# Splitting a weighing around the scores, and blending ahead of the channel-mix projections

### What is the reference?

```python
def _L0_ffn_ref(x, W_r, W_k, W_v, mu_r, mu_k):              # channel mix
    x_prev = jnp.concatenate([jnp.zeros((B, 1, C), x.dtype), x[:, :-1, :]], axis=1)
    xr = mu_r * x + (1.0 - mu_r) * x_prev
    xk = mu_k * x + (1.0 - mu_k) * x_prev
    r = jax.nn.sigmoid(jnp.einsum('btc,dc->btd', xr, W_r))
    k_act = jnp.square(jax.nn.relu(jnp.einsum('btc,dc->btd', xk, W_k)))
    return r * jnp.einsum('btc,dc->btd', k_act, W_v)

def _L0_attn_ref(hidden_states, wq, wk, wv, wo, rel_emb):   # relative-position attention
    ...
    scores = jnp.einsum('bhqd,bhkd->bhqk', q, k) + bias      # bias = rel_emb[buckets of key - query]
    attn = jax.nn.softmax(scores, axis=-1)
    out = jnp.einsum('bhqk,bhkd->bhqd', attn, v)
    return out.transpose(0, 2, 1, 3).reshape(b, s, H * DK) @ wo

x = x + 0.5 * _L0_ffn_ref(_layernorm(x), ...)
x = x + _L0_attn_ref(_layernorm(x), ...)
x = x + 0.5 * _L0_ffn_ref(_layernorm(x), ...)
x = x + 0.5 * _L1_ffn_ref(_layernorm(x), ...)               # two local attention layers
x = x + _L1_attn_ref(_layernorm(x), ...)                    # gated recurrence
x = x + 0.5 * _L1_ffn_ref(_layernorm(x), ...)
```

### What does the change do?

In the attention a weighing is cut into two halves of 128 matmuls. A unit's order on TensorE becomes: half, four scores, half, two scores, output and the three projections, two scores. ScalarE's and VectorE's lists are reordered to go with it. In the channel mix ScalarE writes the earlier tokens times `1 - mu`, VectorE adds `mu` times the tokens, and TensorE multiplies each blend once with the plain weights; four multiplications of weights in the preparation go, and with them the tile `mix_w`. In the local layers GpSimd's list follows the slots that the other engines use.

```diff
...
         self.rope = self.sb("rope", [P, 4, NT, DK])
         self.vec = self.sb("vec", [P, NVEC + 4])
         self.small_w = self.sb("small_w", [P, 5, P])
-        self.mix_w = self.sb("mix_w", [P, 2, 2, P])
         self.near = self.sb("near", [P, 2, P])
         self.arena = self.sb("arena", [P, self.SIZE])
         self.top = 0
...
         self.valued = k.shared("mix_valued")
         self.steps = k.shared("mix_steps")
         self.done = k.shared("mix_done")
+        self.shifted, self.mixed = k.shared("mix_shifted"), k.shared("mix_mixed")
         self.gate = k.carve(B, T)
         self.kact = k.carve(B, T)
+        self.then = k.carve(2, 2, T)
+        self.blend = k.carve(2, 2, T)
 
     def base(self, count):
         return self.use * count
...
         k, nc = self.k, self.k.nc
         if self.act_first:
             self.act_first(act)
+
+        def shift(b):
+            act.wait_ge(*self.ready(b))
+            for j in range(2):
+                if b >= 2:
+                    act.wait_ge(self.mixed, self.base(2 * B) + 2 * (b - 2) + j + 1)
+                nc.scalar.activation(self.then[:, b % 2, j, :], k.y[:, b, 0:T], ACT.Copy, scale=k.vcol(C_OMR + j)).then_inc(self.shifted, 1)
+
+        shift(0)
+        shift(1)
         for b in range(B):
+            if b + 2 < B:
+                shift(b + 2)
             gate, key, value = MIX_BANKS[b % 2]
             act.wait_ge(self.projected, self.base(2 * B) + 2 * b + 1)
             nc.scalar.activation(self.gate[:, b, :], k.ps[:, gate, :], ACT.Sigmoid).then_inc(self.gated, 1)
...
 
         def project(b, j):
 
-            pe.wait_ge(*self.ready(b))
+            pe.wait_ge(self.mixed, self.base(2 * B) + 2 * b + j + 1)
             if b >= 2:
 
                 pe.wait_ge(self.gated if j == 0 else self.relued, self.base(B) + b - 1)
-            bank = k.ps[:, MIX_BANKS[b % 2][j], :]
-            nc.tensor.matmul(bank, k.mix_w[:, j, 0, :], k.y[:, b, 1:PADT], start=True, stop=False)
-            nc.tensor.matmul(bank, k.mix_w[:, j, 1, :], k.y[:, b, 0:T], start=False, stop=True).then_inc(self.projected, 1)
+            nc.tensor.matmul(k.ps[:, MIX_BANKS[b % 2][j], :], k.small_w[:, j, :], self.blend[:, b % 2, j, :],
+                             start=True, stop=True).then_inc(self.projected, 1)
 
         def value(b):
             pe.wait_ge(self.squared, self.base(B) + b + 1)
...
 
     def dve(self, dve):
         k, nc = self.k, self.k.nc
+
+        def blend(b):
+            for j in range(2):
+                dve.wait_ge(self.shifted, self.base(2 * B) + 2 * b + j + 1)
+                if b >= 2:
+                    dve.wait_ge(self.projected, self.base(2 * B) + 2 * (b - 2) + j + 1)
+                nc.vector.scalar_tensor_tensor(out=self.blend[:, b % 2, j, :], in0=k.y[:, b, 1:PADT], scalar=k.vcol(C_MUR + j),
+                                               in1=self.then[:, b % 2, j, :], op0=ALU.mult, op1=ALU.add).then_inc(self.mixed, 1)
+
+        blend(0)
+        blend(1)
         for b in range(B):
+            if b + 2 < B:
+                blend(b + 2)
             dve.wait_ge(self.gated, self.base(B) + b + 1)
             dve.wait_ge(self.valued, self.base(B) + b + 1)
             nc.vector.tensor_tensor(self.gate[:, b, :], k.ps[:, MIX_BANKS[b % 2][2], :], self.gate[:, b, :],
...
                                         start=True, stop=True)
             last.then_inc(self.v_made, 1)
 
-        def score(r):
-            u = r // 2
-            pe.wait_ge(self.q_read, u + 1)
-            pe.wait_ge(self.k_read, u + 1)
-            for i in range(4):
-                h, qt = i % 2, r % 2 * 2 + i // 2
+        def score(r, pair):
+            u, qt = r // 2, r % 2 * 2 + pair
+            if pair == 0:
+                pe.wait_ge(self.q_read, u + 1)
+                pe.wait_ge(self.k_read, u + 1)
+            for h in range(2):
+                i = 2 * pair + h
                 rows = slice(h * DK, (h + 1) * DK)
                 if r >= 1:
                     pe.wait_ge(self.biased, 4 * (r - 1) + i + 1)
                 nc.tensor.matmul(ps[:, T5_S + i, :], self.q[rows, u % 2, qt * P:(qt + 1) * P], self.kk[rows, u % 2, :],
                                  start=True, stop=True).then_inc(self.scored, 1)
 
-        def weigh(u):
-            if u >= 1:
-                pe.wait_ge(self.added, u)
-            pe.wait_ge(self.q_read, min(u + 3, self.UNITS))
-            pe.wait_ge(self.k_read, min(u + 3, self.UNITS))
-            pe.wait_ge(self.v_read, min(u + 2, self.UNITS))
-            pe.wait_ge(self.v_spread, 96 * (u + 1))
-            pe.wait_ge(self.turned, 4 * (u + 1))
-            for c in range(T // self.BLOCK):
+        def weigh(u, half):
+            blocks = T // self.BLOCK
+            if half == 0:
+                if u >= 1:
+                    pe.wait_ge(self.added, u)
+                pe.wait_ge(self.q_read, min(u + 3, self.UNITS))
+                pe.wait_ge(self.k_read, min(u + 3, self.UNITS))
+                pe.wait_ge(self.v_read, min(u + 2, self.UNITS))
+                pe.wait_ge(self.v_spread, 96 * (u + 1))
+                pe.wait_ge(self.turned, 4 * (u + 1))
+            for c in range(half * blocks // 2, (half + 1) * blocks // 2):
                 for a in range(self.GROUPS):
                     rows = slice(a * self.BLOCK, (a + 1) * self.BLOCK)
                     keys = slice(c * self.BLOCK, (c + 1) * self.BLOCK)
...
                         cols = slice(h * DK, (h + 1) * DK)
                         last = nc.tensor.matmul(ps[cols, T5_W + a, 0:P], self.v[rows, u % 2, (a - c) % self.GROUPS, c // self.GROUPS, cols],
                                                 self.pt[rows, u % 2 * 2 + h, :, keys],
-                                                start=(c == 0), stop=(c == T // self.BLOCK - 1))
-            last.then_inc(self.weighed, 1)
+                                                start=(c == 0), stop=(c == blocks - 1))
+            if half == 1:
+                last.then_inc(self.weighed, 1)
 
         def project_out(u):
             pe.wait_ge(self.ot_made, u + 1)
             nc.tensor.matmul(OUT, self.wo[:, u % PAIRS, :], self.ot, start=True, stop=True).then_inc(self.o_made, 1)
 
         for u in range(-2, self.UNITS + 1):
-            scores = 0 <= u + 1 < self.UNITS
+            scores, r = 0 <= u + 1 < self.UNITS, 2 * (u + 1)
             if u >= 1:
-                weigh(u - 1)
+                weigh(u - 1, 0)
             if scores:
-                score(2 * (u + 1))
+                score(r, 0)
+                score(r, 1)
+            if u >= 1:
+                weigh(u - 1, 1)
+            if scores:
+                score(r + 1, 0)
             if u >= 1:
                 project_out(u - 1)
             if u + 2 < self.UNITS:
...
                 k_proj(u + 2)
             if scores:
                 v_proj(u + 1)
-                score(2 * (u + 1) + 1)
+                score(r + 1, 1)
 
     def act(self, act):
         k, nc, ps = self.k, self.k.nc, self.k.ps
...
 
         for u in range(-2, self.UNITS + 1):
             scores, r = 0 <= u + 1 < self.UNITS, 2 * (u + 1)
+            if scores:
+                exp(r, 0)
+                exp(r, 1)
+                exp(r, 2)
             if u >= 1:
                 copy_out(u - 1)
             if scores:
-                exp(r, 0)
-                exp(r, 1)
+                exp(r, 3)
+                exp(r + 1, 0)
+                exp(r + 1, 1)
             if u + 2 < self.UNITS:
                 copy_q(u + 2)
-            if scores:
-                exp(r, 2)
-            if u + 2 < self.UNITS:
                 copy_k(u + 2)
             if scores:
-                exp(r, 3)
                 copy_v(u + 1)
-                for i in range(4):
-                    exp(r + 1, i)
+                exp(r + 1, 2)
+                exp(r + 1, 3)
 
     def dve(self, dve):
         k, nc, ps = self.k, self.k.nc, self.k.ps
...
             xb = k.x[:, u // PAIRS, :]
             nc.vector.tensor_tensor(xb, ps[:, T5_W, :], xb, ALU.add).then_inc(self.added, 1)
 
-        for r in range(self.ROUNDS + 3):
-            scores = r < self.ROUNDS
+        for u in range(-1, self.UNITS + 1):
+            scores, r = u + 1 < self.UNITS, 2 * (u + 1)
             if scores:
-                add_bias(r, 0)
-                add_bias(r, 1)
-            if 1 <= r <= self.ROUNDS:
-                turn(r - 1, 0)
-            if scores:
-                add_bias(r, 2)
-                add_bias(r, 3)
+                for i in range(4):
+                    add_bias(r, i)
                 invert_sums(r, 0)
-            if 1 <= r <= self.ROUNDS:
+            if 0 <= u < self.UNITS:
                 turn(r - 1, 1)
             if scores:
                 invert_sums(r, 1)
-            if r % 2 == 0 and r >= 4:
-                add_out(r // 2 - 2)
+                add_bias(r + 1, 0)
+                add_bias(r + 1, 1)
+                turn(r, 0)
```

(30 more changed lines are left out.)

### What did one profiled run look like?

One profiled execution on the slowest core, in us unless ns is written; L12 is line 12 of the kernel. 1 busy time (PEld: TensorE's weight loads), 2 busy tenths in 40 slices (PEclk: granted clock), 3 DMA queues, 4 the chain that ended last, 5 costly groups with the idle time before them and its releaser, 6 DMA issues.

```text
span 1327.9 us, 39869 instructions
## 1 busy us (share of the span) xinstructions
PE 1168.5 (88%) x15756; PEld 708.9 (53%) x15756; DVE 891.7 (67%) x2394; ACT 884.1 (67%) x2370; POOL 600.6 (45%) x396
## 2 busy tenths in 40 slices
PE   5888978889889787889999999988897989999996
PEld 2345545555555544356666666555455556666662
DVE  1376877868768774468776777765776757776762
ACT  3465655656556554568778787875777778777872
POOL 0155545555455542156555544432443445554540
PEclk8999999999999998989999999998999989999998
DMA  4522222221222211411112111110111111111101
GB/s 149 208 65 59 58 61 57 65 60 52 64 58 61 64 50 26 137 30 38 25 38 45 37 37 26 29 29 9 36 25 28 23 40 37 43 27 30 37 21 40
DMA packets 35656, 67.23 MB, mean 51 GB/s; under 512 B 6752, under 2 KB 8032, under 8 KB 35472
## 3 DMA queue, kind: packets, MB, share of 16 engines
q1 hardware_dynamic: 35472, 64.69, 18.5%
HBM read 15.32 MB, written 1.11 MB: 12 GB/s over the span
## 4 chain that ended last, share of the span: by engine, by line
PE 74%; ACT 8%; issue 8%; DVE 6%; DMA 3%; SPq 1%; POOL 1%; ACTq 0%; DVEq 0%; POOLq 0%
PE ps L450 10%; PE ps L433 9%; PE ps L1104 6%; PE ps L1034 4%; PE ps L1067 4%; PE ps L975 4%; PE ps L1006 4%; PE ps L1046 3%; PE ps L985 3%; PE ps L976 3%; ACT arena L1215 3%; PE ps L1110 3%; PE ps L1074 3%; PE ps L457 3%; PE ps L403 2%
## 5 line engine op out<-in xcount | busy, mean ns | idle before, releaser
L389 POOL TENSOR_TENSOR arena<-arena 128x1024 f32<-128x1024 f32 x128 | 239.8, 1893 | 221.4 <-DVE arena L557 221.4
L501 ACT ACTIVATE arena<-arena 128x512 f32<-128x512 f32 x256 | 182.9, 715 | 99.2 <-DVE arena L543 99.2
L935 POOL TENSOR_TENSOR arena<-arena 128x1024 f32<-128x1024 f32 x64 | 121.4, 1896 | 246.5 <-DVE arena L1349 246.5
L543 DVE CUSTOM_DVE_ANT_0 arena<-ps,arena 128x512 f32<-128x512 f32 x256 | 164.3, 677 | 95.5 <-PE ps L433 95.4
L1215 ACT ACTIVATE arena<-arena 128x128 f32<-128x128 f32 x512 | 198.1, 390 | 44.8 <-DVE arena L1341 44.6
L450 PE MATMUL ps<-arena 32*64 32x128 f32 x8192 | 139.9, 277 | 68.1 <-issue 66.3
L1341 DVE CUSTOM_DVE_ANT_0 arena<-ps,near,arena 128x128 f32<-128x128 f32 x512 | 143.9, 346 | 53.5 <-PE ps L1034 53.5
L450 PEld LDWEIGHTS ps<-arena 32*64 32x64 f32 x8192 | 122.6, 132 | 102.9 <-issue 77.7
L553 DVE STREAM_TRANSPOSE arena<-arena 128x1024 f32<-128x1024 f32 x128 | 157.7, 1232 | 1.4 <-POOL arena L389 1.4
L942 POOL TENSOR_TENSOR arena<-arena 128x1024 f32<-128x1024 f32 x64 | 150.9, 2358 | 0.6 <-PE ps L1006 0.6
L433 PE MATMUL ps<-arena 64*128 64x512 f32 x512 | 135.7, 640 | 2.4 <-issue 1.0
(11 more groups left out here) (128 smaller groups left out, 2115.2 us busy)
## 6 DMA issues: line engine op xcount, KB each, us to landing
arena<-arena SPq DMA_DIRECT2D x192, 128.0 KB, 2.3
arena<-arena SPq DMA_DIRECT2D x64, 192.0 KB
arena<-rel_rows SPq DMA_DIRECT2D x16, 448.0 KB, 9.3
arena<-arena SPq DMA_DIRECT2D x64, 64.0 KB
arena<-y SPq DMA_DIRECT2D x32, 128.0 KB, 2.3
arena<-arena SPq DMA_DIRECT2D x16, 127.8 KB, 2.4
arena<-in_wqkv SPq DMA_DIRECT2D x2, 768.0 KB, 6.5
x<-in_x SPq DMA_DIRECT2D x4, 256.0 KB, 5.5
```

The costliest lines, as they stand in the source:

```text
L389: nc.gpsimd.tensor_tensor(e, e, scale, ALU.mult).then_inc(self.normed, 1)
L501: nc.scalar.activation(self.e[:, r % 3, i, :], self.neg[:, i, :], ACT.Exp, bias=self.nmax[:, i:i + 1], scale=-1.0, accum_out=self.sums[:, ...
L543: nc.vector.tensor_tensor_reduce(out=self.neg[:, i, :], in0=ps[:, T5_S + i, :], in1=self.bias_all[:, 2 * (u % PAIRS) + h, at:at + T], scal ...
```

### How fast was the old version?

| | before |
|---|---|
| median of three runs (range) | 1338.71 us (1338.62 to 1343.34) |
| profiled execution, time / span | 1329.76 us / 1327.9 us |
| TensorE busy, share of the span | 1168.5 us, 88% |
| VectorE busy | 891.7 us, 67% |
| ScalarE busy | 884.1 us, 67% |
| GpSimd busy | 600.6 us, 45% |
| mean granted TensorE clock | 0.971 |
| share of TensorE in the chain that ended last | 74%, of it 10% in L450 and 9% in L433 |

### What did the forecast say?

The prediction took TensorE to set the pace in the attention and the mixes, with VectorE limiting the shortened attention unit. Gains of 43, 6 and 1 us gave 1338.7 - 50 = 1289 us, range 1272 to 1318 us.

### Faster or slower?

Change in run time: -4.5%.

| | before | after |
|---|---|---|
| median (range) | 1341.03 us (1338.62 to 1346.63, 4 runs) | 1282.66 us (1275.77 to 1285.5, 4 runs) |
| profiled execution, time / span | 1329.76 / 1327.9 us | 1282.15 / 1280.3 us |

The ratio is 0.9552, 95% interval 0.9501 to 0.9602: faster by about 58 us. The execution profiled before was 11 us under the median of before, so the two traces account for 1329.8 - 1282.2 = 47.6 us and not for 58.

A forecast was written before the change was run, and what follows sets the result against it.

The forecast's parts named there:

- a unit would shrink from 13.86 to 12.4 us: Relative-position attention: most of TensorE's 2.1 us idle time per unit goes, until VectorE, needing 10.1 us for scores and transposes, stops it.
- the sum: Whole kernel: gains in the attention, the mixes, the preparation and GpSimd's order total 50 us, giving 1289 us.
- The predicted gain for the attention, 43 us: Relative-position attention: 1.4 us saved per unit over 31 units is 43 us.
- the new order on ScalarE and VectorE: Attention: VectorE waits for an exponential behind the output copy; if holes merely move, longer waits add about 0.8 us per unit.
- the pace of 4.29 us per batch: Each mix: TensorE sets this pace with five matmuls; three stay, and copies and blends on ScalarE and VectorE replace two.
- the first projection comes 3 us later: Each mix: the copies and blends on ScalarE and VectorE delay the first projection by some 3 us.
- each mix gains 3 us net: Channel mixes: fewer matmuls less the later first projection give about 3 us per mix, 6 us in all.
- 1 us together: The shorter preparation and GpSimd's order in the local layers give 1 us between them.

### Why was the prediction right?

**The main cause.** The change saves 58 us, and some 44 of them come from the relative-position attention, where TensorE ran out of instructions in the middle of each weighing. The attention's change alone took the kernel from 1338.9 to 1295.3 us. TensorE's idle time with no releaser before the weighing ("holes" below) fell from 66.3 to 19.4 us. That the holes are time in which something else arrives is shown by adding work: eight matmuls of zeros in the middle of each weighing of the old kernel raised TensorE's busy time by 50.7 us and left the median nearly where it was (1341.25 against 1338.94 us), while the holes shrank by 46.8 us. Between two single runs at like granted clock, as a share of full speed, the addition cost 14 us (1344.18 us at 0.973 against 1330.27 us at 0.972), far less than the 64.9 us that the zeros took.

Some 10 of the 58 us lie outside the two profiles, which differ by 47.6 us. The kernel before ran at a granted clock between 0.955 (1349.2 us) and 0.972 (1330.27 us), its profile at 0.971; the changed kernel ran between 0.970 and 0.979. So the gain in the medians goes in part with a higher granted clock. Whether the fewer holes raise it is not shown.

**Why instructions.** Three things in the trace of the old kernel point there. First, no semaphore is waited for inside a weighing. Second, where a weighing has two holes, the piece between them has always the same length. TensorE's timeline before, one such weighing (start us, us; idle before):

```profile
220.49 2.05 PE L450 MATMUL ps<-arena 32*64 32x128 f32 x123
224.49 2.08 PE L450 MATMUL ps<-arena 32*64 32x128 f32 x128 [1.96 <-issue]
228.22 0.44 PE L450 MATMUL ps<-arena 32*64 32x128 f32 x5 [1.65 <-issue]
```

128 matmuls with their 128 weight loads are 256 instructions, counted as the trace records them (two of each for one 32-bit matmul of the program). All nine weighings with two such holes have 128 matmuls between them. The page before has 126 packets of 2.06 MB in all on one instruction queue, 16.4 KB each, for 15756 matmuls and 15756 loads: 250 instructions per packet. That this queue is TensorE's shows in the kernel with the added zeros, whose 1024 further matmuls and loads brought it to 130 packets. Third, the packets' times fit. From the records of that queue in the trace of before, beside TensorE's holes:

```
306.67  packet starts, takes 1.21 us
309.12  TensorE resumes after a hole
310.37  packet starts, takes 1.41 us
...
331.89  packet starts, takes 1.60 us
334.79  TensorE resumes after a hole
335.94  packet starts, takes 1.35 us
338.79  TensorE resumes after a hole, 128 matmuls later
```

In these two weighings the next packet starts 1.2 us after TensorE resumes, takes 1.4 us, and TensorE goes on some 1.2 to 1.5 us after it has landed: from block to block 338.79 - 334.79 = 4.0 us (and 228.22 - 224.49 = 3.7 us in the weighing further up), while 128 short matmuls need 2.08 us. With four long score matmuls between two halves, the second half starts 3.93 us after the first (77.03 - 73.10 in a unit without a hole), about as long as a block takes to come, and with the rest of a unit's long matmuls the next half starts 7.87 us later.

The Trainium skill, "Runtime: NRT & Kernel Launch", section "Instruction fetch mechanics", says that instructions are refilled in 16 KiB blocks of 256, and the trace agrees (16.4 KB per packet, 128 + 128 between two holes). The same section says that crossing a block is mostly hidden, since dispatch is slower than the fill. Here the measurement decides otherwise: such crossings cost 1.0 to 2.5 us each, 40 of them in 31 of the 32 weighings.

**What the cut left.** Seven holes of 1.7 to 2.4 us remained, always in the first half of a weighing, after 97 to 123 of its 128 matmuls: counted back by 256 instructions, a block begins there shortly before the half and is almost all short matmuls. (The last units have no scores left to put between the halves, and smaller holes stand there too.) Such a unit was dear. One at 304.9 us took 15.97 us against 11.80 us without a hole: 2.1 us of idle time, and then a stretch of 3.5 us at a mean granted clock of 0.63. The clock fell after four of the seven holes, and these units took 15.86 to 15.97 us; where it stayed at 1.00 they took 13.94 to 14.79 us.

**The unit's length.** The prediction said that a unit would shrink from 13.86 to 12.4 us, with VectorE as the engine that stops it there. That step failed, though the sum held. A unit without a hole lasts 11.80 us, with TensorE busy for all of it and VectorE for 10.59 us; with the remaining holes the mean over twenty units was 12.99 us. The predicted gain for the attention, 43 us, was met by the runs (43.6 us with the attention's change alone), but partly by luck: between the two profiles, which lie closer in clock, the attention gained 34.0 us, and a unit 0.87 us instead of 1.4.

**The lists.** The prediction named the new order on ScalarE and VectorE only as a cost. It was a condition. With the cut on TensorE but the old lists the holes shrank just as far (20.3 us), but the kernel took 1312.9 us: 30 us went back to waits, such as 53.9 us of VectorE waiting for exponentials in a stretch of 240 us (12.7 us with the new lists). And the new lists without the cut took 1389.2 us, 50 us more than the old kernel. So the cut without the lists keeps 26 of the 58 us, some 12.7 us of them from the mixes and the rest, and the lists without the cut cost time.

**The mixes.** The prediction was that the pace of 4.29 us per batch falls, that the first projection comes 3 us later, and that each mix gains 3 us net. ScalarE's timeline after, the rows of the second activation in the first mix:

```profile
35.54 0.60 ACT L215 ACTIVATE arena<-ps 128x512 f32<-128x512 f32 x1 [0.26 <-PE ps L232]
...
38.12 0.60 ACT L215 ACTIVATE arena<-ps 128x512 f32<-128x512 f32 x1 [0.26 <-PE ps L232]
```

The pace is now 2.58 us per batch. From the last normalised batch to the first projection of the next stage the first mix went from 33.7 to 28.4 us and the second from 27.4 to 25.9 us: 6.8 us together, where 6 were predicted. That agreement is luck. In the kernel before, the first mix began at a granted clock of 0.51 (26 to 33 us in its profile), and its first pair of projections took 2.08 us instead of 1.02. Where the old first mix kept full clock, in the kernel with the added zeros, it took 30.4 us. The second mix is the cleaner measure: the old one kept full clock and took 27.4 us in all three traces that have it, and the new one took 25.9 us in its three, whether the clock fell at its start (two) or not. That is 1.5 us net, half of the forecast: its projections and multiplications became 4.4 us shorter (18.5 to 14.1 us) and began 2.9 us later. The later start was forecast well; the pace was not all won, because at the start ScalarE is the limit (busy for 6.97 of 7.00 us in a trace with the new mix at full clock), with six copies and the loading of its function table ahead of the first activation. No run had the mixes alone.

**GpSimd's list and the preparation.** They were put at 1 us together, and this term was too small: they measured about 4.5 and 0.9 us. The local layers and the recurrence took 769.9 us in all three traces with the old list and 763.4 to 765.4 us in the three with the new one. In the old list GpSimd did the rotation of the tile after the next before it scaled the exponentials in the middle of the local layers. GpSimd's timeline before, the three scalings (L935) around that place, and after (L977):

```profile
895.95 1.90 POOL L935 TENSOR_TENSOR arena<-arena 128x1024 f32<-128x1024 f32 x1 [5.44 <-DVE arena L1349]
...
916.86 1.89 POOL L935 TENSOR_TENSOR arena<-arena 128x1024 f32<-128x1024 f32 x1
...
938.18 1.90 POOL L935 TENSOR_TENSOR arena<-arena 128x1024 f32<-128x1024 f32 x1 [3.66 <-DVE arena L1349]
```

```profile
851.25 1.90 POOL L977 TENSOR_TENSOR arena<-arena 128x1024 f32<-128x1024 f32 x1 [3.92 <-DVE arena L1393]
862.33 1.90 POOL L977 TENSOR_TENSOR arena<-arena 128x1024 f32<-128x1024 f32 x1 [9.18 <-DVE arena L1393]
...
888.42 1.90 POOL L977 TENSOR_TENSOR arena<-arena 128x1024 f32<-128x1024 f32 x1 [3.66 <-DVE arena L1393]
```

The first to the third took 42.2 us before and 37.2 us after: 5.1 us, and the middle one comes 11 instead of 21 us after the first. This happens once. TensorE's first matmul starts 1.8 us earlier, half of it by the preparation (from VectorE's first instruction on the loaded tables to the first matmul 2.4 us before and 1.5 us after) and half because the loads were done 0.9 us sooner in that execution.

### What carries over to other kernels?

A hole on an engine with no releaser, in a run of very short instructions, that comes back after a fixed number of them, is worth testing by putting idle work, such as matmuls of zeros, into it: if the time rises by much less than that work takes, the engine was waiting for something that comes meanwhile. If packets of the instruction queue also land shortly before each resumption, as here, that something is its instructions, and long instructions that have to be done anyway belong there. Cutting the run is only half of it. The engines that feed and read it need their lists in the new order too, or the time won comes back as waits: here 30 us of 58.

### What did the hardware show that was not expected?

TensorE can run out of instructions in a straight list: blocks of 256 followed each other after 3.7 and 4.0 us in two weighings, and 128 short matmuls with their loads were through in 2.08 us. A hole can cost twice. After one of 2.1 us the granted clock had a mean of 0.63 for the next 3.5 us, and the unit lost 15.97 - 11.80 = 4.2 us; after one of 2.42 us the clock stayed at 1.00, and the unit lost 14.62 - 11.80 = 2.8 us.
